# Spreading the cross-attention keys on ScalarE instead of GpSimd, and new pacing waits for the scatters

## What was changed

The keys' product leaves GpSimd. ScalarE makes the same tile by four activations, one per copy, each with a column of the mask as its per-partition scale; the mask becomes float32. ScalarE does this at the head of its step, ahead of `maxrows` and the exponentials. On GpSimd the row numbers are now written between the second and the third scatter. The scatters' waits move: the second waits for the first score matmul instead of the first maximum, the third for the second maximum instead of the layer norm's output, the fourth for the third maximum instead of the fourth.

```diff
@@ -76,7 +76,7 @@
         ident16, ones16 = sb("ident16", [P, P], F16), sb("ones16", [P, P], F16)
         iotaC = sb("iotaC", [P, C])
         thr, mult = sb("thr", [P, 1]), sb("mult", [P, 1])
-        bmask = sb("bmask", [P, QD], F16)
+        bmask = sb("bmask", [P, QD])
         x1s = [sb(f"x1s{p}", [P, E]) for p in range(4)]
         ctxs = [sb(f"ctxs{p}", [P, C]) for p in range(4)]
         FW = E + C
@@ -570,16 +570,7 @@
 
             words = xs.rearrange("n w -> (n w)").unsqueeze(1)
 
-            def keys(i, c):
-
-                b, p = 4 * i + c, c % 4
-                pool.wait_ge(s("klo_ready"), b + 1)
-                pool.wait_ge(s("aux_ready"), b + 1)
-                free(pool, "L2_ps", NQ * (b - 3))
-                pool.tensor_tensor(bd[p][0:TOPS, :, :], src[p][0:TOPS, :].unsqueeze(1).to_broadcast([TOPS, QD, C]),
-                                   bmask[0:TOPS, :].unsqueeze(2).to_broadcast([TOPS, QD, C]), ALU.mult).then_inc(s("bd_ready"), 1)
-
-            def scatter(i, c, paced=False):
+            def scatter(i, c, paced=False, between=None):
 
                 b, p = 4 * i + c, c % 4
                 pool.wait_ge(s("row_to"), b + 1)
@@ -587,13 +578,15 @@
                 pause(pool)
                 for r in range(TOP):
                     if paced and r == 1:
-                        pool.wait_ge(s("mx_ready"), NQ * (b + 7) + 1)
+                        pool.wait_ge(s("L1_ps"), NQ * (b + 7) + 1)
                         pause(pool)
+                    if r == 2 and between is not None:
+                        between(i, c + 3)
                     if paced and r == 2:
-                        pool.wait_ge(s("x2_ready"), b + 4)
+                        pool.wait_ge(s("mx_ready"), NQ * (b + 7) + 2)
                         pause(pool)
                     if paced and r == 3:
-                        pool.wait_ge(s("mx_ready"), NQ * (b + 7) + NQ)
+                        pool.wait_ge(s("mx_ready"), NQ * (b + 7) + 3)
                         pause(pool)
                     pool.indirect_dma_start(words, bass.IndirectOffsetOnAxis(ap=slots[p][:, r:r + 1], axis=0),
                                             xrow[p][:, r, 0:RW], None).then_inc(s(f"scattered{p}"), 16)
@@ -606,11 +599,9 @@
                 pool.tensor_copy(xrow[p][:, :, E:RW].bitcast(U32), results[:, bass.ds(b, 1), :].rearrange("p b k -> p k b")).then_inc(s("row_to"), 1)
 
             def step(i, c):
-                if there(i, c + 1):
-                    keys(i, c + 1)
                 if there(i, c - 6):
-                    scatter(i, c - 6, there(i, c + 1))
-                if there(i, c - 3):
+                    scatter(i, c - 6, there(i, c + 1), row_numbers if there(i, c - 3) else None)
+                elif there(i, c - 3):
                     row_numbers(i, c - 3)
 
             steps(pool, step)
@@ -1166,6 +1157,16 @@
                     act.wait_ge(s(f"q_in{(c - 2) % 4}"), 48 * (i + (c - 2) // 4) + 48)
                 act.activation(qhl[p % 2][:, 0, :], psQx, ACT.Copy).then_inc(s("qhi_ready"), 1)
 
+            def keys(i, c):
+
+                b, p = 4 * i + c, c % 4
+                act.wait_ge(s("klo_ready"), b + 1)
+                act.wait_ge(s("aux_ready"), b + 1)
+                free(act, "L2_ps", NQ * (b - 3))
+                for h in range(QD):
+                    ins = act.activation(bd[p][0:TOPS, h, :], src[p][0:TOPS, :], ACT.Copy, scale=bmask[0:TOPS, h:h + 1])
+                ins.then_inc(s("bd_ready"), 1)
+
             def maxrows(i, c):
                 b, p = 4 * i + c, c % 4
                 act.wait_ge(s("M_ps"), b + 1)
@@ -1199,6 +1200,8 @@
             def step(i, c, between=None):
                 if there(i, c + 1):
                     queries(i, c + 1)
+                if there(i, c):
+                    keys(i, c)
                 if there(i, c - 1):
                     maxrows(i, c - 1)
                 if there(i, c - 2):
@@ -1252,6 +1255,8 @@
             scales1(NG - 2)
             front(0, 3)
             normal1(NG - 2)
+            act.wait_ge(s("pool_setup"), setup_steps["cross"])
+            keys(0, 0)
             squares(NG - 1)
             head_scales(NG - 1)
             for c in range(1, FULL - 1):
```

## The program it belongs to

```python
qp = einsum('bld,ed->ble', q, Wq)
scores = einsum('bld,bmd->blm', qp, kv)
idx = argmax(scores, axis=-1)
mem = take_along_axis(kv, idx[..., None], axis=1)     # one context row per token
mk, mv = split(einsum('bld,ed->ble', mem, Wkv), 2, axis=-1)   # 8 numbers each
qh = qp.reshape(b, l, 16, 8).transpose(0, 2, 1, 3)
logits = einsum('bhld,bmd->bhlm', qh, mk) / sqrt(8)
attn = softmax(logits, axis=-1)
out = einsum('bhlm,bmd->bhld', attn, mv)
```

```python
logits = x @ router_w + router_b
topw, topi = top_k(softmax(logits), 4)
```

## The kernel as it stood

| | us |
|---|---|
| median of 3 runs | 645.89 (643.87 to 651.28) |
| profiled execution, its own time | 644.46 |
| span of its trace | 642.7 |
| TensorE busy | 507.1 (79%) |
| VectorE busy | 434.0 (68%) |
| GpSimd busy | 403.2 (63%) |
| ScalarE busy | 378.4 (59%) |
| GpSimd, the keys' product (line 579), 32 times | 22.4 |
| GpSimd, scatters of tokens (line 598), 128 times | 128.6 |

### Profiler output for the unedited kernel

The page is one execution under the profiler, slowest core; times in us unless marked ns, Lnnn a source line. Parts: engine busy times, 40 slices in busy tenths (PEclk is TensorE's granted clock), DMA queues, the critical chain, the costliest instruction groups (busy, mean ns, idle before and its releaser), DMA issues.

```text
span 642.7 us, 16364 instructions
## 1 busy us (share of the span) xinstructions
PE 507.1 (79%) x4226; PEld 404.6 (63%) x4226; DVE 434.0 (68%) x1502; ACT 378.4 (59%) x1051; POOL 403.2 (63%) x494
## 2 busy tenths in 40 slices
PE   5878788778988888788888545878888888787994
PEld 2555556556766666566565335777777777685583
DVE  4869889956878888878887678444455544543266
ACT  3658689826877767667666233545556555544156
POOL 1776765400136777767777767767777777777490
PEclk9779799977989999999998658989999999989999
DMA  6000010011223333323225845332333333331782
GB/s 213 18 18 18 17 44 2 15 35 38 58 64 88 91 91 91 93 75 93 80 72 140 258 131 146 90 93 84 94 92 94 97 88 96 82 98 36 252 316 88
DMA packets 86497, 59.23 MB, mean 92 GB/s; under 512 B 39052, under 2 KB 76946, under 8 KB 86192
## 3 DMA queue, kind: packets, MB, share of 16 engines
q1 hardware_dynamic: 76624, 41.26, 23.4%
q0 software_dynamic: 8672, 16.87, 7.9%
q10 hardware_dynamic: 1152, 0.53, 0.3%
HBM read 32.24 MB, written 23.14 MB: 86 GB/s over the span
## 4 chain that ended last, share of the span: by engine, by line
issue 20%; POOL 15%; PE 15%; DMA 13%; DVE 6%; SPq 1%; DVEq 1%; ACT 1%; POOLq 1%; ACTq 1%
POOL xs L598 8%; DMA ys<-yout,xin 6%; DMA xin<-xs 4%; POOL ys L625 4%; PE bank L976 3%; PE bank L986 2%; POOL bd L579 2%; PE bank L1023 2%; DMA out_dram<-o 2%; DVE yout L1824 2%; SPq L390 1%; PE bank L1029 1%; PE bank L965 1%; DMA xs<-xrow,slots 1%; DVEq L1812 1%
## 5 line engine op out<-in xcount | busy, mean ns | idle before, releaser
L625 POOL DMA_INDIRECT ys<-yout,xin x143 | 148.7, 1040 | 50.6 <-issue 37.3
L598 POOL DMA_INDIRECT xs<-xrow,slots x128 | 128.6, 1005 | 64.7 <-issue 55.2
L1814 DVE COPY wcur<-wall 128x642 f32 x143 | 67.6, 515 | 57.2 <-DVE yout L1824 56.7
L1283 ACT ACTIVATE hid<-bank,wcur 128x128 f32<-128x128 f32 x286 | 81.8, 369 | 40.2 <-PE bank L986 37.3
L1179 ACT ACTIVATE Ex<-bank 77x512 f32<-77x512 f32 x128 | 71.7, 588 | 24.9 <-PE bank L777 13.6
L976 PE MATMUL bank<-xinT,wcur 128*128 128x128 f32 x572 | 81.6, 288 | 3.6 <-issue 3.5
L1558 DVE TENSOR_REDUCE mx<-bank 128x4 f16<-128x308 f32 x128 | 60.9, 476 | 32.9 <-PE bank L760 30.2
L986 PE MATMUL bank<-wcur,hid 128*128 128x128 f32 x572 | 78.4, 282 | 0.0
L976 PEld LDWEIGHTS bank<-xinT,wcur 128*128 128x128 f32 x572 | 73.5, 201 | 5.3 <-issue 4.4
L986 PEld LDWEIGHTS bank<-wcur,hid 128*128 128x128 f32 x572 | 72.7, 199 | 0.1
L965 PE MATMUL bank<-ident,xin 128*128 128x128 f32 x143 | 31.9, 306 | 39.7 <-DMA xin<-xs 34.4
(11 more groups left out here) (232 smaller groups left out, 1195.9 us busy)
## 6 DMA issues: line engine op xcount, KB each, us to landing
xin<-xs SPq DMA_DIRECT2D x143, 64.5 KB, 1.9
yin<-ys SPq DMA_DIRECT2D x16, 512.0 KB, 10.5
qs<-qtrip SPq DMA_DIRECT2D x96, 32.0 KB
ys<-yout,xin POOLq DMA_INDIRECT x143
xTg<-xT_dram SPq DMA_DIRECT2D x8, 256.0 KB, 2.9
X<-x_dram SPq DMA_DIRECT2D x1, 2048.0 KB, 9.4
x1s<-X SPq DMA_DIRECT2D x32, 64.0 KB
qtrip<-qhl SPq DMA_DIRECT2D x32, 64.0 KB
```

The costliest lines, as they stand in the source:

```text
L598: pool.indirect_dma_start(words, bass.IndirectOffsetOnAxis(ap=slots[p][:, r:r + 1], axis=0), xrow[p][:, r, 0:RW], None).then_inc(s(f"scatt ...
L625: pool.indirect_dma_start(ys, bass.IndirectOffsetOnAxis(ap=xin[d][:, j, E:RW].bitcast(U32), axis=0), yout[d % WR][:, j, :], None, bounds_c ...
L1283: ins = act.activation(hid[d % 2][:, j, c, :], psH[d % 2][:, (j * NI + c) * P:(j * NI + c + 1) * P], ACT.Gelu, bias=wcur[d % WR][:, j, 2 * ...
L1814: ins = dve.tensor_copy(wcur[d % WR][:, j, :], wrow[:, bass.ds(dve.snap(col[j], min_val=0, max_val=(NE - 1) * WROW), WROW)])
```

## Forecast, written ahead of the run

It took GpSimd, handing over the keys late in the 25 scattering steps, as the limit: 25 times 0.6 us is 15 us off 645.9, less 2 us for steps where other waits end last, giving 633 us, likely 627 to 643.

## Measured

New time over old: 1.0144, so slower.

The changed kernel takes 656.60 us (median of 10 runs, 654.62 to 661.45), the kernel before 647.47 us beside it (median of 10, 643.87 to 652.93). The ratio is 1.0144, with a 95% interval of 1.0101 to 1.0186: slower by 9 us. The prediction was 633 us, faster.

What follows compares the result with a forecast made beforehand.

Steps and rivals of the forecast that it cites:

- the price of the four copies: ScalarE, each scattering step: four added copies estimated at 0.55 us, leaving ScalarE at about 5.3 us per step, not the limit.
- the keys wait on GpSimd: Scattering steps: the keys' product queues behind other GpSimd work; moved, keys ready near 306.5 instead of 307.54, step 6.05 us.
- this path, with 0.3 us given back: ScalarE, scattering steps: maximum rows wait behind the keys and logits behind these, giving back some 0.3 of 1.0 us.
- the steps before the scatters should not move: Steps before the scatters, like the experts' stage behind, keep their time; only the 25 scattering steps change.
- its way to the other side: Strongest rival: ScalarE's dependent chain becomes the step's limit at 6.8 us or more; time about 649 us.
- the other half of that rival: In the 649 us rival, scatters released earlier slow VectorE beside them; no separate size given.

## Afterwards

### Why the prediction was wrong

**The cause of the slower time.** ScalarE needs four activations of 348 ns (345 by the median), 1.10 us together, for the tile that GpSimd made in 0.70 us, and it makes them in front of the mask rows and thus of the logits. In the batches before the scatters start GpSimd was idle, so nothing is gained there for the longer path, and in the scattering steps the gain is only 0.12 us each. With the tile of the first seven batches given back to GpSimd, and ScalarE still making the other 25, the kernel took 647.5 us against 646.5 for the kernel before (ratio 0.9996, 0.9962 to 1.0030), where the full change took 656.6 (ratio 1.0144): so the whole loss of 9 us hangs on where the tile of those seven batches is made. Of it the profiled executions of these two kernels place 2.7 us ahead of the first batch's attention output and 3.0 us in the four steps behind that; the rest could not be placed. With the four copies shortened to one activation of 0.55 us (which leaves out three of the four masks) the kernel took 632.4 us.

**The step that failed: the price of the four copies.** The prediction put them at 0.55 us (0.22 + 3 x 0.11), from a pair of ScalarE activations that started 0.11 us apart, the first of which took 0.22. Those two read PSUM and carry no per-partition operand. The copies read SBUF and take a mask column as scale: 0.345 us each, 0.25 us from start to start, 1.10 us for four. That is a term sized at half; how much of it comes from the memory and how much from the column was not separated. The nearer row was in the trace of the kernel before: four activations of 128x128 from SBUF with a scale and a bias column took 1.65 us, 478 ns each, starting (1.65 - 0.478) / 3 = 0.39 us apart. The Trainium skill, "ScalarE: Activation LUTs", section "What ACT_TABLE_LOAD costs", gives 186 ns plus 0.833 ns per column, 93 ns more for each column operand, and 93 ns of overlap between neighbours. By it a copy of 77 columns with one such operand would take 343 ns and four of them 1.09 us, an estimate from the page's figures; the trace agrees, with 345 ns and 1.10 us.

**What the mechanism was worth.** The prediction had the keys wait on GpSimd and a step fall from 6.71 to 6.05 us when they left it. The wait was real: from the start of the keys' last operand to the score matmul it fell from 2.27 to 1.63 us in the step shown. But the step goes with the start of the logits, which need the copies and, behind them on ScalarE, the mask rows. From the operand to the logits the mean over twenty scattering steps fell only from 2.34 to 2.22 us, by 0.12 us, and a step at full clock fell from 6.69 to 6.57 us, by the same 0.12 us, in place of 0.65. The prediction had this path, with 0.3 us given back; at 0.55 us for the copies its step would have held. With a single activation of that length the operand was 1.68 us ahead of the logits, 0.66 us less than before, and a step took 6.04 us. That this kernel took 632.4 us, against 633 forecast, is in part chance: it lost 3.0 us up to the first batch's output and 0.8 us in the four steps behind, and it had no drop of TensorE's clock over twenty scattering steps, where the changed kernel had three.

**The stretch before the scatters.** The prediction said that the steps before the scatters should not move. They moved most. Four steps that took 22.66 us took 25.68. There GpSimd had made the tile in parallel with ScalarE's mask rows, the logits starting 1.35 us after the operand; on ScalarE the two are in series and the logits start after 2.09 us. This would have failed at the forecast length of the copies too: with the single activation of 0.55 us the four steps still took 23.45 us. The prediction did name ScalarE's chain as the step's limit as its way to the other side, at 649 us, but for scattering steps of 6.8 us or more. ScalarE's chain did become the limit there, with steps of 6.57 us at full clock and 6.80 with the low clock counted in; what it cost most is outside the scattering steps. Nor did earlier scatters slow VectorE, the other half of that rival: one of its maxima took 479 ns, against 476 before.

**The start of the pipeline.** The first batch's copies were placed behind a norm of 1.65 us on ScalarE. The first score matmul came at 140.09 us instead of 136.99, and the first batch's attention output 4.2 us later. With these copies alone moved ahead of the norm the matmul was back at 137.00 us and the kernel took 653.7 us, 2.9 less, with intervals that overlap. The prediction had not looked at the order of that one call.

**The new waits of the scatters** changed nothing that can be measured: with the old waits and the keys on ScalarE the kernel took 659.4 us, ratio 1.0164 (1.0095 to 1.0234), beside 1.0144 (1.0101 to 1.0186).

**What stays open.** TensorE's granted clock fell to 0.50 (1.2 GHz) for 13.5 us from 191.5 us on, where the kernel before had it low for 3.4 us from 184 on, and three steps there took 25.9 us instead of 22.1. In both kernels it came behind the same pause: TensorE waited 1.39 us for an exponential that stood behind 1.63 us of norm on ScalarE. So that pause does not tell why one episode was four times as long as the other. The kernel with the first seven batches on GpSimd had the long low clock too and still took no more than the kernel before by its medians, and the profiled execution of the kernel before was one of its quicker ones (644.5 us, median 646.5). So these 3.8 us are a difference of two profiled executions, and how much of it the change causes in the mean was not settled. In the twenty steps that follow, the changed kernel had three drops of 3.4 us and the kernel before one; each makes two steps longer and costs 7.35 + 7.25 - 2 x 6.57 = 1.5 us. In these traces the two more of them take 3.0 us, more than the 20 x 0.12 = 2.4 us that the steps gain; whether the change brings them was not settled either. The kernel with the first seven batches on GpSimd had three as well.

### What to carry to other kernels

Price an operation that is moved to another engine by a row of that engine with the same memory and the same kind of operands, and count its fixed cost once per instruction: four short activations cost twice one long one here. Then ask, stage by stage, whether the engine that gives the work away is busy there: where it is idle, the move only puts two things in series. Moving work only in the stage where the giver is the limit, and leaving the start-up as it was, took the loss away; it brought no gain (647.5 us against 646.5), since the copies' 1.10 us leave only 0.12 us of gain in a scattering step. And follow a shorter wait to the next instruction that needs a second input: the score matmul came 0.64 us earlier, the logits behind it 0.25 us.

### What the runs showed of the hardware

A short activation's time is mostly fixed: 345 ns for 77 columns and 552 ns for 308, from SBUF with a column as scale. From these two the estimate is 0.9 ns per column and about 0.28 us for each instruction. Two of these copies in a row overlap by 0.09 us (345 ns long, 0.25 us from start to start).

With the product gone, GpSimd's four scatters of 0.96 us each leave it busy for 19.6 us of a stretch of 33.5, where it had been busy for 23.9. Where no wait holds it, it idles 0.30 us from the end of one scatter to the start of the next, and at the wait for the first score matmul 1.15 us.

The granted clock can differ between kernels before their difference can matter: the kernel with the old scatter waits had it at 0.50 from 165.1 us for 13.6 us, ahead of its first scatter at 193.6 us, where the changed kernel, with the same program up to there, had it at 1.00. That episode made its four steps 30.2 us long instead of 25.7. Between two profiled executions a difference of 4 us can be such an episode; the medians of the timed runs decide.
